# A DLRM tower on one core: another load order, x turned later, z1's sum and top1 moved, ScalarE reordered

**Profile.** The page is one execution under the profiler, slowest core; times in us unless marked ns, Lnnn a source line. Parts: engine busy times, 40 slices in busy tenths (PEclk is TensorE's granted clock), DMA queues, the critical chain, the costliest instruction groups (busy, mean ns, idle before and its releaser), DMA issues. The chain is left out here.

```text
span 912.4 us, 25539 instructions
## 1 busy us (share of the span) xinstructions
PE 756.7 (83%) x10784; PEld 511.4 (56%) x10784; DVE 684.8 (75%) x614; ACT 548.3 (60%) x938; POOL 589.4 (65%) x628
## 2 busy tenths in 40 slices
PE   0006279888998999999997999999988999799977
PEld 0002146546675667566674766566755767476756
DVE  2017489596879889898889887978879878988820
ACT  0002177574767677776766676757767676767651
POOL 6777777777777777777777777777777777200000
PEclk9998579999999999999999999999999999999988
DMA  5257586878788877886888778897888788865300
GB/s 160 42 112 173 130 209 155 209 166 186 172 199 195 203 174 195 207 208 166 192 194 200 182 169 194 196 200 173 193 214 190 167 192 201 205 163 158 99 1 1
DMA packets 146790, 153.89 MB, mean 169 GB/s; under 512 B 105138, under 2 KB 116004, under 8 KB 146292
## 3 DMA queue, kind: packets, MB, share of 16 engines
q1 hardware_dynamic: 126436, 141.86, 62.1%
q0 software_dynamic: 19968, 10.26, 9.0%
q10 hardware_dynamic: 272, 0.14, 0.1%
HBM read 141.94 MB, written 15.47 MB: 173 GB/s over the span
## 5 line engine op out<-in xcount | busy, mean ns | idle before, releaser
L265 POOL DMA_INDIRECT x_rows<-in_tbl,ids_sb x624 | 589.2, 944 | 192.5 <-issue 189.9
L305 DVE TENSOR_TENSOR array<-held_ps,array 117x1024 f32<-117x1024 f32 x256 | 300.8, 1214 | 21.9 <-ACT held_ps L347 15.4
L347 ACT ACTIVATE held_ps<-array 117x1024 f32<-117x1024 f32 x192 | 195.8, 1020 | 176.7 <-DMA array<-x_fields 110.1
L480 PE MATMUL hidden_ps<-pairs,w_pair 117*32 117x256 f32 (+1 forms) x3072 | 207.7, 402 | 71.5 <-DVE pairs L305 68.5
L480 PE MATMUL hidden_ps<-array,w_pair 117*32 117x256 f32 x4096 | 258.2, 394 | 0.0
L305 DVE TENSOR_TENSOR pairs<-held_ps,array 117x1024 f32<-117x1024 f32 x128 | 153.8, 1202 | 115.0 <-DMA array<-x_fields 86.3
L498 PE MATMUL aux_ps<-x_diag,hx 64*128 64x80 f32 x2048 | 147.9, 285 | 76.7 <-ACT gram_x L347 44.2
L498 PEld LDWEIGHTS aux_ps<-x_diag,hx 64*128 64x128 f32 x2048 | 128.1, 192 | 131.6 <-ACT gram_x L347 58.5
L480 PEld LDWEIGHTS hidden_ps<-array,w_pair 117*32 117x32 f32 x4096 | 129.3, 114 | 94.5 <-issue 18.5
L480 PEld LDWEIGHTS hidden_ps<-pairs,w_pair 117*32 117x32 f32 (+1 forms) x3072 | 96.0, 114 | 139.2 <-issue 77.3
L347 ACT ACTIVATE gram_h<-aux_ps 64x320 f32<-64x320 f32 x256 | 110.1, 430 | 71.1 <-PE aux_ps L498 62.4
(11 more groups left out here) (23 smaller groups left out, 170.7 us busy)
## 6 DMA issues: line engine op xcount, KB each, us to landing
array<-x_fields SPq DMA_DIRECT2D x768, 156.0 KB
x_rows<-in_tbl,ids_sb POOLq DMA_INDIRECT x624
x_fields<-x_rows SPq DMA_DIRECT2D x64, 80.0 KB
x_fields<-x_fields SPq DMA_DIRECT2D x16, 320.0 KB
x_fields<-x_rows SPq DMA_DIRECT2D x64, 76.0 KB
w_second<-in_w_pairs SPq DMA_DIRECT2D x1, 1280.0 KB
w_final<-in_w_final SPq DMA_DIRECT2D x1, 640.0 KB
wt<-in_w_top SPq DMA_DIRECT2D x1, 512.0 KB
```

The costliest lines, as they stand in the source:

```text
L265: pool.indirect_dma_start(out=x_rows[p][:, f * DIM:(f + 1) * DIM], out_offset=None, in_=tables[f], in_offset=bass.IndirectOffsetOnAxis(ap= ...
L305: nc.vector.tensor_tensor(bufs[into][0:rows, :], factor[0:rows, :], bufs[sbuf_m][0:rows, :], ALU.mult).then_inc(products, 1)
L347: return nc.scalar.activation(out, in_, ACT.Copy)
L480: last = nc.tensor.matmul(hidden_ps[n % 2][KTILE * g:KTILE * (g + 1), h * half:(h + 1) * half], w_pair[0:rows, c, h * KTILE:(h + 1) * KTIL ...
```

**Timings so far.**

- median of 3 runs: 919.76 us (912.03 to 920.18)
- profiled execution, its own time: 914.56 us
- profiled execution, span: 912.4 us
- TensorE (PE) busy; mean granted clock: 756.7 us (83%); 0.955
- VectorE (DVE) busy: 684.8 us (75%)
- ScalarE (ACT) busy: 548.3 us (60%)
- GpSimd (POOL) busy: 589.4 us (65%)
- one product on VectorE; one turn of hidden; one turn of x: 1.20 to 1.22 us; 0.71 us; 2.36 us
- array loads: 768 DMAs of 156 KB

**Computes.**

```python
e = stack([tbl_f[ids[:, f]] for f in range(39)], axis=1)     # (2048, 39, 32)
conv1 = einsum('bid,bjd,ijk->bkd', e, e, W1)                 # k = 128
hidden1, final1 = conv1[:, :64], conv1[:, 64:]
conv2 = einsum('bid,bjd,ijk->bkd', e, hidden1, W2)           # k = 128
z = sum(concat([final1, conv2], axis=1), axis=2)             # (2048, 192)
h = relu(concat([z, dense_ctx], axis=1) @ W_top1 + b_top1)   # 512
h = relu(h @ W_top2 + b_top2)                                # 256
y = h @ W_top3
```

**Patch.**

`LOAD_ORDER` becomes the order in which the products take the arrays. VectorE turns a tile's x after the third product of its second quarter instead of before the first product of its first, and adds z1's halves after the fifth product of the third quarter instead of behind the seventh. TensorE runs top1 after the fourth product of the third quarter instead of after the second. ScalarE's copies are put in another order, quarter by quarter. The work itself is the same.

```diff
@@ -64,15 +64,17 @@
 BUFFERS = ARRAYS + 3
 CHUNK_INTO = {into: c for c, (_, _, into) in enumerate(PRODUCTS)}
 FIRST_ORDER = (0, 3, 1, 2)
-LOAD_ORDER = (1, 2, 0, 3)
+LOAD_ORDER = (0, 3, 1, 2)
 STORE_AT = (2, 3)
 HELD = 3
 
 SETS = 3
 LEAD = 1
-HIDDEN_TURN_AT = 2
-
-TOWER_AT = {(1, 2): "z", (2, 1): "top1", (3, 1): "top2", (3, 2): "y"}
+HIDDEN_TURN_AT = (2, 2, 2, 2)
+X_TURN_AT = (1, 2)
+Z1_SUM_AT = (2, 4)
+
+TOWER_AT = {(1, 2): "z", (2, 3): "top1", (3, 1): "top2", (3, 2): "y"}
 GRAM_AT = {3: 0, 6: 1}
 
 
@@ -327,17 +329,17 @@
             for n in range(TOTAL + LEAD):
                 t, q = divmod(n, QUARTERS)
                 turned = n - 1 - LEAD
-                if n < TOTAL:
-                    if q == 0:
+                if n == TOTAL:
+                    turn_hidden(turned)
+                    break
+                for c in range(CHUNKS):
+                    multiply(n, c)
+                    if c == HIDDEN_TURN_AT[q] and turned >= 0:
+                        turn_hidden(turned)
+                    if (q, c) == X_TURN_AT:
                         turn_x(t)
-                    for c in range(CHUNKS):
-                        multiply(n, c)
-                        if c == HIDDEN_TURN_AT and turned >= 0:
-                            turn_hidden(turned)
-                else:
-                    turn_hidden(turned)
-                if n - LEAD > QUARTERS and (n - LEAD) % QUARTERS == 1:
-                    sum_z1((n - LEAD) // QUARTERS - 1)
+                    if (q, c) == Z1_SUM_AT and t:
+                        sum_z1(t - 1)
             turn_hidden(TOTAL - 1)
             sum_z1(TILES - 1)
 
@@ -351,6 +353,8 @@
 
             def hold(n, m):
 
+                if n >= TOTAL:
+                    return
                 act.wait_ge(loaded[n % SETS][m], 16 * len(OFFSETS[m]) * (n // SETS + 1))
                 k = HELD * n + m
                 if k >= 2:
@@ -378,6 +382,8 @@
 
             def take_gram(n, s):
 
+                if n < 0:
+                    return
                 act.wait_ge(aux_ready, AUX["gram", n, s])
                 q = n % QUARTERS
                 cols = slice((q * GRAM_STEPS + s) * GBLOCKS * GROUPS, (q * GRAM_STEPS + s + 1) * GBLOCKS * GROUPS)
@@ -433,27 +439,41 @@
             for n in range(TOTAL):
                 t, q = divmod(n, QUARTERS)
                 ahead = n + LEAD
-                if ahead < TOTAL:
+                if q == 0:
                     hold(ahead, 2)
-                if q % 2 == 0:
-                    spread_x(t, q // 2, (0, 1))
-                if t and q == 1:
-                    take_z(t - 1)
-                if t and t % PAIR == 0 and q == 2:
-                    take_top1(t - 1)
-                if t and t % PAIR == 0 and q == 3:
-                    take_top2(t - 1)
-                    take_y(t - 1)
-                if ahead + 1 < TOTAL:
+                    take_gram(n - 1, 0)
+                    spread_x(t, 0, (0, 1))
                     hold(ahead + 1, 0)
-                if n:
+                    take_gram(n - 1, 1)
+                    spread_x(t, 0, (2, 3))
+                    hold(ahead + 1, 1)
+                elif q == 1:
+                    hold(ahead, 2)
+                    if t:
+                        take_z(t - 1)
+                    hold(ahead + 1, 0)
                     take_gram(n - 1, 0)
-                if ahead + 1 < TOTAL:
                     hold(ahead + 1, 1)
-                if n:
                     take_gram(n - 1, 1)
-                if q % 2 == 0:
-                    spread_x(t, q // 2, (2, 3))
+                elif q == 2:
+                    hold(ahead, 2)
+                    spread_x(t, 1, (0, 1))
+                    hold(ahead + 1, 0)
+                    if t and t % PAIR == 0:
+                        take_top1(t - 1)
+                    take_gram(n - 1, 0)
+                    hold(ahead + 1, 1)
+                    take_gram(n - 1, 1)
+                    spread_x(t, 1, (2, 3))
+                else:
+                    hold(ahead, 2)
+                    if t and t % PAIR == 0:
+                        take_top2(t - 1)
+                        take_y(t - 1)
+                    hold(ahead + 1, 0)
+                    take_gram(n - 1, 0)
+                    hold(ahead + 1, 1)
+                    take_gram(n - 1, 1)
             for s in range(GRAM_STEPS):
                 take_gram(TOTAL - 1, s)
             take_z(TILES - 1)
```

**Forecast.** The prediction took GpSimd's never-waiting gathers, 48.9 us per tile, as the bound, with VectorE and TensorE almost equal. It took 5.5 + 2 + 2 = 9.5 us once from 919.8, about 910 us, between 897 and 927.

**After the run.** The kernel now needs 0.86% more time.

The changed kernel takes 924.32 us (median of 20 runs, 917.95 to 931.21) against 918.13 us before (20 runs, 911.83 to 927.96): a ratio of 1.0086, with a 95% interval of 1.0058 to 1.0114. It is slower by 0.9%. The ratio compares the fast runs; between the two medians it is 0.7%. The profiled execution has a span of 921.1 us (before: 912.4), at a mean granted TensorE clock of 0.954 (before: 0.955), so the clock hardly differs.

What follows compares the result with a forecast made beforehand.

Steps and rivals of the forecast that it cites:

- beyond half a microsecond per tile: Tile cycles, GpSimd 48.9 us against VectorE 49.3: a faster VectorE can give at most about half a microsecond per tile.
- the 48.9 of the forecast: GpSimd's gathers: 589.2 us of work and 192.5 idle make 781.7 us, 48.9 per tile.
- about 9.5 us, once: Following the gathers more closely: 5.5 + 2 + 2 us off the end, once, not per tile.
- 5.5 for loading the first product's arrays first: Fourth-quarter loads: about half of the 13.2 us until the first product is saved, 5 to 6 us.
- 2 for the store: Second store of a tile's rows, begun 6 to 8 us after its gathers, landing taking about 5: 2 us counted.
- 2 for ScalarE's order: ScalarE's new order of copies may give 2 us more.
- The loop from a gather's end to the next release: Row buffer: 5 + 14.5 + 10.8 + 18.3 make 48.6 us, against GpSimd's 48.9, no slack left.
- The term of 18.3 us: In the row buffer's loop: 18.3 us from a tile's first product until x is turned.
- If 2 us more are needed, GpSimd waits in each of 14 tiles: Row buffer's release: waits total 28 us, less 9.5, about 938 us; slower by over 1% had chance 0.18.
- a mean of 49.3: VectorE's tiles follow each other by (821.06 - 525.53) / 6 = 49.3 us.

**Why the prediction was wrong.**

The main cause of the outcome is a wait that the change adds to GpSimd. A tile's rows lie in one of two buffers, and a buffer is gathered into again only when its x has been turned by VectorE. The turn now comes a quarter and three products later, and in every second tile from tile 3 to tile 13 (counted from 0) it ended behind the gather that was running: GpSimd waited for it six times, 21.9 us in all (0.3 us of each would have been issue), and its last gather started 19.8 us later. With the turn alone put back to a tile's start the kernel took 908.54 us, a ratio of 0.992 to the kernel before, against 1.0086 with the whole change. With the late turn alone, in the kernel before, it took 942.36 us, a ratio of 1.028, and GpSimd waited in nine tiles. Both directions agree, and the whole change with the turn behind the first quarter's last product, 6 to 9 us sooner behind a tile's first product in the tiles that had made GpSimd wait, had no such wait and took 911.02 us, a ratio of 0.992.

Point by point:

- *The gathers never wait, so beyond half a microsecond per tile the gain can only come from following them more closely.* Held as a bound. They follow each other by 48.7 us per tile (the 48.9 of the forecast has the wait at the start in it), and the last one starts at 781 us in each of the four kernels that don't hold them back: the kernel before, the load order alone, and the change with the turn at a tile's start or behind the first quarter. But the kernel before did not keep their pace. SyncE stores a tile's rows to DRAM in two parts, and behind the second store stand the next loads. This store began 4.3 us behind the end of tile 5's last gather and 7 to 13 us behind it in tiles 10 to 15, where it no longer waited for the rows but only for its place in SyncE's queue. With the new load order alone it was 4 to 7 us in those tiles.
- *Following the gathers more closely is worth about 9.5 us, once: 5.5 for loading the first product's arrays first, 2 for the store, 2 for ScalarE's order.* Held in size, for the load order. Alone, in the kernel before, it took 907.31 us, a ratio of 0.990, some 9 us. In its profile the last second store starts 3.2 us sooner (787.10 against 790.32), and the end is 4.8 us nearer to that store. In the changed kernel the store stands 4.0 us nearer to the gathers and the end 7.1 us nearer to the store, 11.1 together, but part of this can come from the held gathers themselves: with the turn put back the last second store began some 9 us behind the last gather's start, as before. The new order on ScalarE, counted as 2 us, was not borne out: the whole change with only the turn put back measured 0.992 (0.988 to 0.995), not better than the load order alone at 0.990 (0.986 to 0.994), and VectorE waited 61.5 us for held copies in it against 29.2. ScalarE's order, the moved sum of z1 and the moved top1 were not tried by themselves.
- *The loop from a gather's end to the next release takes 48.6 us, against GpSimd's 48.9, so it just fits.* This step failed. The term of 18.3 us from a tile's first product to its turned x, given without a row and as one figure for every tile, was the one that was off. It fits the even tiles (18.0 to 19.6 us in the changed kernel), but it measured 23.1 to 24.8 us in the odd tiles from tile 3 on. In tile 11 it was 23.8 us, because VectorE waited there three times (1.49, 2.53 and 1.48 us) for held copies, the arrays that ScalarE copies to PSUM for the products. The other terms in that tile were 5.4 us for landing (5 forecast), 11.2 to the first product (14.5) and 11.3 for the quarter (10.8), 51.7 us in all against the 48.7 of a tile's gathers. The tower, the dense layers of two tiles, stands in the even tiles; it reaches ScalarE while VectorE is already in the odd tile that follows, and held copies queue behind it. Tile 1, with no tower ahead, took 19.3 us. This is read from the traces, and no run took the tower away. The even tile 10's turn came 3.5 us before the gather ended, and that spare time can't be passed on, as the gathers follow each other on GpSimd.
- *If 2 us more are needed, GpSimd waits in each of 14 tiles, 28 us, and the time is 938.* The mechanism was named, but as the unlikely case. It is what happened, with six waits of 3 to 4 us instead of fourteen of 2. The 19.8 us of delay less the 11.1 us by which the end followed the gathers more closely leaves 8.7 us in the profiles (921.1 against 912.4), and 6.2 us between the medians.

The alternation could have been read ahead. VectorE's timeline of the kernel before has the turns of x in three tiles that follow each other:

```profile
525.53 2.40 DVE L279 STREAM_TRANSPOSE hx<-x_rows 128x1248 f32<-128x1248 f32 x1
...
577.30 2.33 DVE L279 STREAM_TRANSPOSE hx<-x_rows 128x1248 f32<-128x1248 f32 x1
...
625.61 2.38 DVE L279 STREAM_TRANSPOSE hx<-x_rows 128x1248 f32<-128x1248 f32 x1
```

They are 51.8 and 48.3 us apart, where the forecast went by a mean of 49.3. The turns at 525.53 and 577.30 are those of tiles 9 and 10. Most of the difference lies in the odd tile's first two quarters, where VectorE waits for held copies 3.2 us in all; these are its lines for tile 9, and tile 10 has no such wait there:

```profile
536.21 3.49 DVE L305 TENSOR_TENSOR array<-held_ps,array 117x1024 f32<-117x1024 f32 x3 [1.70 <-ACT held_ps L347]
541.17 1.23 DVE L305 TENSOR_TENSOR pairs<-held_ps,array 117x1024 f32<-117x1024 f32 x1 [1.48 <-ACT held_ps L347]
```

A loop that has 0.3 us to spare in a tile without these waits has none in a tile with them. In tile 11 they came to 3.2 us in the kernel before, 3.6 with the late turn alone, 3.0 with the whole change but the turn at a tile's start, and 5.5 in the changed kernel. So neither part alone made them that long; the late turn and the rest of the change did so together. The late turn with the new load order and ScalarE's old order was not run, and how much of the loss it would keep stays open.

**What to carry to other kernels.**

When a change moves the instruction that gives a buffer back, add up the whole loop from that release to the next one, in the slowest tile and not in a typical one: here 51.7 us against 48.7 made a steady wait of 3 to 4 us in every second tile, and everything that the better load order had gained was lost. An engine that is 65% busy by the profile can still be the limit: GpSimd's idle time in the kernel before was 0.30 us of issue behind every gather, so a look at what ended its idle time tells more than the share. (The Trainium skill, "Perfetto Trace Analysis", section "Optimization Strategy", says that a gap that repeats on the engine that should be saturated can mean that there is no room for the next tile, by the number of buffers. The waits of 3.31 and 3.85 us shown for GpSimd are such gaps, for one of two row buffers, and they went when the buffer was given back earlier.) A turn that was later than at a tile's start by one quarter (12 to 17 us) cost nothing that the runs can tell, and one that was later by three products more cost 1.7%, from 0.992 to 1.0086.
